# Output weights of an attention kernel: made in the attention stage instead of the projection stage

**Profiler page.** One profiled execution on the slowest core, in us unless ns is written; L12 is line 12 of the kernel. 1 busy time (PEld: TensorE's weight loads), 2 busy tenths in 40 slices (PEclk: granted clock), 3 DMA queues, 4 the chain that ended last, 5 costly groups with the idle time before them and its releaser, 6 DMA issues. The chain is left out here.

```text
span 2104.7 us, 33281 instructions
## 1 busy us (share of the span) xinstructions
PE 2019.5 (96%) x10707; PEld 1570.3 (75%) x10736; DVE 1509.6 (72%) x3243; ACT 1087.1 (52%) x2431; POOL 1609.6 (76%) x1336
## 2 busy tenths in 40 slices
PE   5999999999999999789999999999999999969998
PEld 4667677676676666579989999899989888835554
DVE  6987888777877777566666666666666655569885
ACT  3343322333222222366666666666666656569996
POOL 3446777777776665698888888888888887649998
PEclk9999999999999999999999999999999999989999
DMA  4212322422422221354112212122112221011121
GB/s 133 73 55 67 113 94 94 110 94 94 110 74 80 88 72 46 111 163 164 49 46 58 59 52 60 47 58 59 49 46 58 59 57 43 16 51 61 62 69 46
DMA packets 146175, 154.60 MB, mean 73 GB/s; under 512 B 85563, under 2 KB 116821, under 8 KB 145109
## 3 DMA queue, kind: packets, MB, share of 16 engines
q1 hardware_dynamic: 143892, 144.09, 22.8%
q0 software_dynamic: 2112, 8.39, 1.2%
HBM read 95.81 MB, written 56.63 MB: 72 GB/s over the span
## 5 line engine op out<-in xcount | busy, mean ns | idle before, releaser
L466 POOL TENSOR_TENSOR rope<-rope,rope_sin 128x448 f32<-128x448 f32 x384 | 449.6, 1186 | 295.2 <-DVE rope_sin L738 230.3
L1004 POOL TENSOR_SCALAR probs<-probs,r_sum 128x375 f32<-128x375 f32 x448 | 553.2, 1239 | 133.7 <-DVE r_sum L1176 133.4
L1170 DVE TENSOR_REDUCE neg_max<-bank 128x1 f32<-128x375 f32 x448 | 244.2, 545 | 255.5 <-PE bank L1046 250.7
L1130 ACT CAST pT<-bank 125x384 fp32r<-125x384 f32 x448 | 215.6, 481 | 219.4 <-PE bank L1053 216.8
L1180 DVE TENSOR_TENSOR pT<-bank,pT 125x384 fp32r<-125x384 f32 x448 | 247.2, 552 | 69.0 <-ACT pT L1130 68.7
L1122 ACT ACTIVATE probs<-bank,neg_max 128x375 f32<-128x375 f32 x448 | 260.4, 581 | 46.8 <-DVE neg_max L1170 44.1
L735 DVE TENSOR_TENSOR rope<-bank,cos_q_sb 128x448 f32<-128x448 f32 x384 | 237.5, 619 | 61.8 <-PE bank L474 61.4
L1053 PE MATMUL bank<-ident,probs 128*125 128x128 f32 x1344 | 222.8, 275 | 6.1 <-DVE pT L1180 3.1
L1053 PEld LDWEIGHTS bank<-ident,probs 128*125 128x125 f32 x1344 | 207.5, 187 | 15.7 <-issue 10.2
L613 ACT CAST q_high<-bank 128x448 fp32r<-128x448 f32 x128 | 68.1, 532 | 281.5 <-PE bank L474 281.4
L472 PE MATMUL bank<-xT,WqT 128*128 128x448 f32 x512 | 199.6, 390 | 13.7 <-DVE xT L681 7.1
(11 more groups left out here) (135 smaller groups left out, 4627.7 us busy)
## 6 DMA issues: line engine op xcount, KB each, us to landing
absorbed_scratch<-absorbed SPq DMA_DIRECT2D x128, 224.0 KB, 2.1
s_then_weights_then_keys<-absorbed_scratch SPq DMA_DIRECT2D x128, 224.0 KB, 3.2
s_then_weights_then_keys<-in_L_ffn_w SPq DMA_DIRECT2D x8, 1024.0 KB, 5.5
wvo_scratch<-wvo_parts SPq DMA_DIRECT2D x16, 512.0 KB, 2.9
Wvo<-wvo_scratch POOLq DMA_DIRECT2D x4, 2048.0 KB, 9.6
s_then_weights_then_keys<-in_x SPq DMA_DIRECT2D x32, 224.0 KB, 2.6
x_rows<-in_x SPq DMA_DIRECT2D x28, 256.0 KB, 4.6
x_scratch<-x_rows SPq DMA_DIRECT2D x28, 256.0 KB, 2.1
```

What stands on the lines that cost most here:

```text
L466: nc.gpsimd.tensor_tensor(rope[:, v % RS, j, :], rope[:, v % RS, j, :], rope_sin[:, j, :], ALU.add).then_inc(summed, 1)
L1004: nc.gpsimd.tensor_scalar(probs[:, m % PR, :], probs[:, m % PR, :], r_sum[:, 1, m % LAG:m % LAG + 1], None, ALU.mult).then_inc(scaled, 1)
L1130: nc.scalar.copy(pT[:, 0, :, tile_cols(m)], probs_out(m)).then_inc(p_high, 1)
L1170: nc.vector.tensor_reduce(neg_max[:, m % LAG:m % LAG + 1], score_in(m), AX.X, ALU.max, negate=True).then_inc(maxed, 1)
```

**Old kernel.**

| what | value |
|---|---|
| median of 3 runs | 2106.63 us (2104.57 to 2110.85) |
| the profiled execution | 2106.53 us, span 2104.7 us |
| granted TensorE clock, mean | 0.991 |
| TensorE (PE), share of the span | 96% |
| GpSimd (POOL) | 76% |
| VectorE (DVE) | 72% |
| ScalarE (ACT) | 52% |
| first score of `attend` starts | 875.9 us |
| first matmul of the output projection starts | 928.4 us |
| last score starts | 1831 us |

**Computes.**

```python
x = x + tanh(g_xattn) * attention(layernorm(x), ctx_512, ...)   # x: 32 x 112 x 512
x = x + tanh(g_ffn) * bitlinear_ffn(layernorm(x), w1, w2)
# attention, for each of 16 heads:
q_big   = rope((hidden_q @ Wq.T) @ w_kc_q)       # 384 wide
q_r     = q_big @ W_qr                           # 64 wide
k_r     = rope(kv_c) @ W_kr                      # kv_c: 32 x 375 x 128
attn    = softmax(q_r @ k_r.T)
ctx_c   = attn @ rope(kv_c)                      # 128 wide
ctx_lat = ctx_c @ w_kc_kv[h].T
out     = concat(ctx_lat over heads) @ Wo.T
```

**Modification.** The products `kv_in x woT` leave `project`, with their splits, stores and tiles. `attend` makes them in the slots 2, 3, 5, 6, 8, 9, ..., 23, 24: SyncE loads `Wo` and `w_kc_kv` of a head into two buffers (the rows of `x1` serve for `Wo`, the first residual rows come after slot 25), TensorE multiplies into the bank of the output projection, ScalarE and VectorE write both parts straight into `Wvo`. All sixteen products use the one bank, so each waits until VectorE has read the one before. GpSimd's four DMAs from DRAM are gone.

```diff
@@ project, sync/tensor/scalar/vector: loads, product, split and store are removed @@
-            if kind == "wvo":
-                if n + 1 < H:
-                    load_wo(n + 1)
-                    load_kv(n + 1)
-                store_wvo(n)
...
-            if kind == "wvo":
-                pe.wait_ge(kv_got, 16 * (n + 1))
-                pe.wait_ge(wo_got, 16 * (n + 1))
-                mm = nc.tensor.matmul(out, kv_in[:, :], woT[:, :], start=True, stop=True)
...
-            if kind == "wvo":
-                if n >= 1:
-                    act.wait_ge(wvo_kept, 16 * n)
-                nc.scalar.copy(wvo[:, 0, :], src).then_inc(wvo_high, 1)
...
-            if kind == "wvo":
-                dve.wait_ge(wvo_high, n + 1)
-                nc.vector.tensor_tensor(wvo[:, 1, :], src, wvo[:, 0, :].bitcast(F32), ALU.subtract).then_inc(spare_read, 1)
@@ attend @@
-    WVO_SLOTS = (4, 7, 11, 14)
+    def wvo_at(m):
+
+        return next((h for h in range(H) if 2 + 3 * h // 2 == m), None)
@@ attend, sync @@
+        def load_wo(h):
+            if h >= 2:
+                sp.wait_ge(wvo_made, h - 1)
+            sp.dma_start(x1[:, h % 2, :], t["WoT"][h]).then_inc(wo_got[h % 2], 16)
+            sp.dma_start(wkv[:, h % 2, :], t["L0_xattn_w_kc_kv"][h]).then_inc(wo_got[h % 2], 16)
+
+        load_wo(0)
         load_q(3)
-        load_res(0)
-        load_res(1)
+        load_wo(1)
         load_kv(1)
         for m in range(NSLOT):
             if m < NM and chunk_begun(m) is not None and chunk_begun(m) + 4 < NCH:
                 load_q(chunk_begun(m) + 4)
+            if wvo_at(m) is not None and wvo_at(m) + 2 < H:
+                load_wo(wvo_at(m) + 2)
+            if m == 26:
+                sp.wait_ge(wvo_made, H)
+                load_res(0)
+                load_res(1)
@@ attend, gpsimd @@
         for m in range(NM):
-            if m in WVO_SLOTS:
-                c = WVO_SLOTS.index(m)
-                pool.dma_start(w["Wvo"][:, c * CH:(c + 1) * CH, :, :],
-                               t["wvo"][c * CH:(c + 1) * CH].rearrange("h p k d -> p h k d")).then_inc(wvo_got[c], 16)
             divide(m)
@@ attend, tensor @@
+            if q == 0:
+                pe.wait_ge(wvo_ready, H)
             if h % CH == 0:
-                pe.wait_ge(wvo_got[h // CH], 16)
                 pe.wait_ge(part_low, CPB * whole_at(i) + h // CH + 1)
...
+        def output_weight(h):
+            pe.wait_ge(wo_got[h % 2], 32 * (h // 2 + 1))
+            if h >= 1:
+                pe.wait_ge(wvo_ready, h)
+            nc.tensor.matmul(out_rows, wkv[:, h % 2, :], x1[:, h % 2, :], start=True, stop=True).then_inc(wvo_made, 1)
+
         turn_kv(0)
         for m in range(NSLOT):
             if m < NM:
                 score(m)
+            if wvo_at(m) is not None:
+                output_weight(wvo_at(m))
             if LAG <= m < NM + LAG:
                 turn_probs(m - LAG)
@@ attend, scalar @@
+        def wvo_lead(h):
+            act.wait_ge(wvo_made, h + 1)
+            nc.scalar.copy(w["Wvo"][:, h, 0, :], out_rows).then_inc(wvo_high, 1)
...
             if m < NM:
                 exponent(m)
+            if wvo_at(m) is not None:
+                wvo_lead(wvo_at(m))
             if m < NM and q_begun(m) is not None:
                 q_lead(q_begun(m))
@@ attend, vector @@
+        def wvo_rest(h):
+            dve.wait_ge(wvo_high, h + 1)
+            nc.vector.tensor_tensor(w["Wvo"][:, h, 1, :], out_rows, w["Wvo"][:, h, 0, :].bitcast(F32),
+                                    ALU.subtract).then_inc(wvo_ready, 1)
...
             if 1 <= m <= NM:
                 invert(m - 1)
+            if wvo_at(m - 1) is not None:
+                wvo_rest(wvo_at(m - 1))
             if context_at(m - 1) is not None:
                 low(context_at(m - 1))
```

More of the change, by code:

```diff
@@ L166, in project @@
     kc_in = sb("kc_in", [P, 3, P])
-    kv_in = sb("kv_in", [P, DC])
-    woT = sb("woT", [P, DM])
-    wvo = sb("wvo_parts", [P, 2, DM], F32R)
     halves = sb("x_halves", [S, GB, 6])
@@ L191, in project @@
     wq_got, kc_got = sem("wq_got"), sem("kc_got")
-    r_got, wo_got, kv_got = [sem(f"r_got{i}") for i in range(HR)], sem("wo_got"), sem("kvw_got")
-    kc_high, kc_done, wq_high, wq_done, wvo_high, wvo_kept = (
-        sem("kc_high"), sem("kc_done"), sem("wq_high"), sem("wq_done"), sem("wvo_high"), sem("wvo_kept"))
+    r_got = [sem(f"r_got{i}") for i in range(HR)]
+    kc_high, kc_done, wq_high, wq_done = sem("kc_high"), sem("kc_done"), sem("wq_high"), sem("wq_done")
     spare_filled, spare_read = sem("spare_filled"), sem("spare_read")
@@ L210, in project @@
     PAIRED = HR * NG
-    wvo_units = [(PAIRED + 6 * h + 2) | 1 for h in range(H)]
     def last_unit(h):
@@ L234, in spare_use @@
         h, g = units[u]
-        if pos == 0 and u in wvo_units:
-            return "wvo", wvo_units.index(u), None
         if pos == 2 and g in (5, 7) and h - HR < JOBS:
@@ L288, in load_r @@
             sp.dma_start(Wr[:, h % HR, :], t["Wr"][h]).then_inc(r_got[h % HR], 16)
[L290 to L302, removed]
         def load_w(j):
@@ L373, in _ @@
             load_r(h)
-        load_wo(0)
-        load_kv(0)
         load_wq(2)
@@ L416, in _ @@
         sp.wait_ge(scale_kept, scales_kept(JOBS))
-        sp.wait_ge(wvo_kept, 16 * H)
     @block.gpsimd
@@ L805, in attend @@
     cos_k, sin_k, kv_raw, kv_tmp, QC = key_views(early["stay"])
+    wkv = early["stay"][:, 4 * DQ + QS * CW:4 * DQ + QS * CW + 2 * DC].rearrange("p (e d) -> p e d", e=2)
     q_parts = sb("q_parts", [P, 2, 2 * CW], F32R)
@@ L814, in attend @@
     ctx_ring = sb("ctx_ring", [P, 2, H, CT], F32R)
-    x1 = sb("x1_rows", [P, 2, DM])
+    x1 = sb("wo_then_x1_rows", [P, 2, DM])
     halves = sb("halves", [P, 6])
     w_got, zeroed = sem("ffn_weights_got"), sem("zeroed")
-    wvo_got = [sem(f"wvo_got{c}") for c in range(CPB)]
+    wo_got = [sem("wo_got0"), sem("wo_got1")]
+    wvo_made, wvo_high, wvo_ready = sem("wvo_made"), sem("wvo_high"), sem("wvo_ready")
     q_got, kv_got, kv_step = early["q_got"], early["kv_got"], early["kv_step"]
@@ L1554 @@
     t["w2s"] = nc.dram_tensor("w2s_scratch", (DM,), F32, kind="Internal").ap()
-    t["wvo"] = nc.dram_tensor("wvo_scratch", (H, P, 2, DM), F32, kind="Internal").ap()
     t["x1"] = nc.dram_tensor("x1_scratch", (B, S, DM), F32, kind="Internal").ap()
```

**Predicted.** The prediction took TensorE to bound the projection and later slots, GpSimd the first 26 attention slots. With 13.8 us off and 8 to 10 back, 4 to 6 us faster, it gave 2102 us, range 2091 to 2111.

**Effect.** New time over old: 1.0022, so close to no change.

The median is 2112.59 us (8 runs, 2111.93 to 2115.29) against 2107.48 us before (8 runs, 2104.57 to 2110.85): ratio 1.0022, 95% interval 1.0013 to 1.0031. The change made the kernel slower by about 5 us.

A forecast was written before the change was run, and what follows sets the result against it.

The forecast's parts named there:

- The saving in the projection: In the projection, bound by TensorE: sixteen output weights at 0.86 us each, 13.8 us off the path, copies, stores and loads hidden.
- The wait for the bank: In the first 26 attention slots: TensorE waits for ScalarE's and VectorE's copies, 2.3 us about seven times, 15 to 16 us.
- the base that the waits were added to: In the first 26 attention slots: TensorE's 45 us of work, 31 its own and 14 products; 60 to 62 with waits.
- nothing was regained: In the later attention slots: TensorE bounds them, so none of the time lost in the first 26 slots comes back.
- The way to the slower side: In the first 26 slots: stalls add to GpSimd's waits, 20 us or more, time 2114 us; slower had chance 0.12.
- GpSimd's DMAs: In the first 26 attention slots: GpSimd, the bounding engine, loses four DMA issues of 0.87 us, 3.5 us.

**Why the prediction was wrong.**

It said 2102 us, in a range from 2091 to 2111: 13.8 us saved in the projection, 8 to 10 us given back in the first 26 slots of attention. The time was 2112.59 us, slower than before by 5 us.

**Main cause.** All sixteen products share one PSUM bank, and every second one comes in the very next slot. TensorE then idles until ScalarE and VectorE have read the product before: 16.6 us recorded in twelve waits, six of them 1.9 us each. With the same products in two banks that wait is 0.2 us, the 26 slots take 54.1 us instead of 75.0, and the kernel takes 2093.29 us instead of 2112.59. One shared bank, with the clock drops that its waits bring, is the difference between 15 us faster and 5 us slower than the kernel before.

**The saving in the projection: right in place, too small.** The prediction took 0.86 us a head from the spacing of matmuls, 13.8 us in all, and held the copies for hidden. Taking the weights out of the projection and putting nothing back made that part 18.6 us shorter and the kernel 17.2 us faster (2091.32 us). The trace of the kernel before shows the rest on VectorE: its subtract for the weight stood ahead of the one that TensorE's next piece of work waits for, and at eleven of sixteen heads TensorE went on late, 4.9 us in sum.

**The wait for the bank: the chain right, the sum right in part by luck.** The prediction named the chain (probabilities 0.48, exponential 0.58, sum 0.20, upper half 0.59, lower half 0.69 us) and put it at 2.3 us, about seven times, 15 to 16 us in sum. The trace shows that chain. But the eight odd heads waited 1.4 to 1.9 us each, 14.3 us together, and four even heads, which the prediction left out, 2.4 us: misses that cancel in the 16.6 us. The stretch with the waits but at full clock (69.3 us, with filler in six of the waits, small matmuls whose results nobody reads) less the one without waits (54.1 us) gives 15.2 us.

**The step that failed: the base that the waits were added to.** The prediction said that TensorE has 45 us of work in these slots, 31 of its own by columns streamed and 14 of products, so 60 to 62 us with the waits. In the changed kernel TensorE was busy for 58.3 us there, with 17.9 us of the stretch at half the clock. With the products in two banks, almost without waits, the stretch takes 54.1 us, 9 us more than 45. TensorE's busy time in the stretch, for the kernel before, the changed kernel and the one with two banks (stretch and its length in us; busy us of TensorE, its operand loads, VectorE, ScalarE and GpSimd, with the number of instructions; granted clock; DMA share and GB/s):

```profile
875.90:928.40 52.50, 41.35 (x210) 36.25 (x211) 31.19 (x83) 33.68 (x94) 51.10 (x48) 0.91 0.69 214
862.50:937.50 75.00, 58.34 (x243) 44.83 (x243) 39.53 (x96) 40.55 (x107) 46.91 (x43) 0.88 0.38 107
859.90:913.90 54.00, 51.30 (x242) 40.04 (x243) 39.71 (x97) 40.01 (x108) 47.14 (x43) 0.95 0.52 143
```

A count of columns at full clock leaves out that, in the kernel with two banks, 5.6 us of the stretch run at half the clock, which costs up to 2.8 us, and that 2.7 us are holes even without the shared bank; the remaining 3 to 4 us are not broken down. The direct reading would have come nearer: in the kernel before, TensorE's records fill 41.4 of the stretch's 52.5 us (9.5 us of it at half the clock), and with 13.8 us of products that is 55.2 us.

**The term that was missing: the clock.** While TensorE waited, busy 3.02 of 5 us ahead of the first drop, the granted clock fell to the lower of its two levels, 1.2 GHz, four times between 877 and 918 us, and the work after four of the six long waits ran at half speed: 0.57 us for a context matmul that takes 0.36. The prediction gave the clock no term. With filler matmuls in six of the waits the clock stayed at 1.00, and the stretch was 5.7 us shorter between two single executions (the kernel 3.75 us by the medians). The Trainium skill says in "TensorE: Matmul & The Clock Gate", Part 1, that TensorE's clock is gated by how busy the engine has been of late; the trace agrees, with 0.66 granted from 877 to 882 us behind the 3.02 of 5 us, and 1.00 there with the filler. A like busy share, 3.08 of 5 us from 882 to 887 us, had no drop behind it, so the share alone does not tell when.

Taken as differences of the measured stretches, 54.1 us without waits, 15.2 for the waits and 5.7 for the clock make up the 75.0 us. Of that, 52.5 had been spent before, so 22.5 came back against 18.3 saved, 4.2 us more; the medians differ by 5.1. From the output projection on nothing was regained, as the prediction said (1176.3 us before, 1176.0 after).

**The way to the slower side: near in size, another mechanism.** The prediction's strongest rival had the stalls add to the waits for GpSimd, 20 us or more, and the time at 2114 us. TensorE's recorded waits, two lines of the kernel before and one of the changed kernel (us in total, times, longest), show that the shared bank's waits took the place of GpSimd's:

```profile
PE bank L1044 <- POOL q_parts L999: 9.1, 5, 2.5
PE bank L1053 <- POOL probs L1004: 1.5, 3, 0.6
...
PE bank L1062 <- DVE Wvo L1194: 16.6, 12, 1.9
```

In the changed kernel no matmul of the stretch has a recorded wait for GpSimd. TensorE's idle time rose by only 5.5 us (11.2 to 16.7); the other 17.0 us are busy time, 13.8 of them the products.

**GpSimd's DMAs: not tested alone.** The prediction counted 3.5 us fewer on the engine that had set the pace. In the changed kernel it was busy for 46.9 of the 75.0 us, so they can hardly have shown there; no run put these DMAs back alone.

**What to carry to other kernels.**

Work that fits into the holes of a stage by its sum has to fit by its waits too: give products that ScalarE and VectorE read two banks in turn whenever the next one comes within the readers' chain, here 2.4 us. Take the base of such a sum from the stretch as measured, not from columns at full clock, and give waits of TensorE a second price for the clock that may fall behind them, as it did after four of six long waits here. What a spare slot costs where it is now includes what its copies put off on the engines beside it: here 18 us instead of 14.

**What the runs showed of the hardware that was not expected.**

Extra matmuls that compute nothing made the kernel faster, by 3.75 us, since TensorE's clock stayed up.

Time at the lower clock cost nothing where TensorE was not the limit. With the attention stage of the kernel before, whose first 26 slots GpSimd bounds, these slots took 52.5 us with 9.5 us at the lower clock, and 52.5 us again with 12.3 (weights taken out of the projection).

Up to unit 24 of the projection (the 25th of its 128 pieces of work, ahead of the first output weight) the kernels all do the same work on TensorE, yet the profiled executions, one of each, reached it after 191.5 us (before), 196.4 (changed), 194.3 (weights taken out), 194.1 (two banks) and 195.8 us (filler). Up to that point 6.8, 20.5, 13.7, 13.7 and 13.7 us ran at the lower clock. So the clock goes with the fastest and the slowest, but does not tell 195.8 from 194.1 us. The last four have the same projection and still differ by 2.3 us, so part of this is chance of the execution. Whether the change itself moves this start was not tried. The Trainium skill says in "TensorE: Matmul & The Clock Gate", Part 1, that the number of slow matmuls at a kernel's start varies from run to run; no run here shows that for one kernel, since each was profiled once, but kernels with the same projection had 20.5 and 13.7 us at the lower clock up to here.
